# Split first statistics in two stages, copies first in the cross-attention, and grouped statistics in the last attention of a transformer kernel

**Profile.** One profiled execution on the slowest core, in us unless ns is written; L12 is line 12 of the kernel. 1 busy time (PEld: TensorE's weight loads), 2 busy tenths in 40 slices (PEclk: granted clock), 3 DMA queues, 4 the chain that ended last, 5 costly groups with the idle time before them and its releaser, 6 DMA issues. The chain is left out here.

```text
span 2992.4 us, 47092 instructions
## 1 busy us (share of the span) xinstructions
PE 2487.3 (83%) x15892; PEld 1808.3 (60%) x15892; DVE 1767.3 (59%) x4181; ACT 1334.7 (45%) x3308; POOL 838.1 (28%) x777
## 2 busy tenths in 40 slices
PE   4777599999996998798999999797787887547874
PEld 3555356666664776567989999564455555325553
DVE  5666668888885887430000000243699989767884
ACT  2222167777774445332222222132466666536553
POOL 1000056666663444510000000340112121133443
PEclk9999799999997999899999999799899999778875
DMA  3000000101003201611212112430000000010001
GB/s 73 1 0 0 28 30 29 32 28 32 28 23 102 109 29 49 180 44 32 66 59 66 61 62 65 114 85 27 22 15 21 15 21 9 4 42 15 18 11 50
DMA packets 134918, 126.86 MB, mean 42 GB/s; under 512 B 44416, under 2 KB 126151, under 8 KB 133880
## 3 DMA queue, kind: packets, MB, share of 16 engines
q1 hardware_dynamic: 120632, 103.99, 11.7%
q0 software_dynamic: 5760, 12.87, 1.4%
q10 hardware_dynamic: 8384, 8.24, 0.9%
HBM read 82.26 MB, written 40.95 MB: 41 GB/s over the span
## 5 line engine op out<-in xcount | busy, mean ns | idle before, releaser
L1792 DVE COPY ex_y<-ex_ps_y 112x512 f32<-112x512 f32 x40 | 27.7, 692 | 518.5 <-PE ex_ps_y L1759 518.5
L1759 PE MATMUL ex_ps_y<-moe_w,ex_hT 128*112 128x256 f32 x1280 | 282.9, 379 | 0.0
L844 ACT ACTIVATE ca_es<-ca_scores,ca_nm 125x112 f32<-125x112 f32 x1024 | 257.3, 402 | 36.1 <-DVE ca_nm L703 36.1
L1781 ACT ACTIVATE ex_hT<-ex_ps_h 128x448 f32<-128x448 f32 x160 | 86.9, 543 | 407.4 <-PE ex_ps_h L1749 407.4
L1759 PEld LDWEIGHTS ex_ps_y<-moe_w,ex_hT 128*112 128x112 f32 x1280 | 223.3, 177 | 46.7
L1749 PE MATMUL ex_ps_h<-ex_xT,moe_w 128*128 128x224 f32 x1280 | 250.5, 354 | 1.1 <-ACT ex_xT L1773 1.1
L1749 PEld LDWEIGHTS ex_ps_h<-ex_xT,moe_w 128*128 128x128 f32 x1280 | 243.5, 191 | 4.4 <-ACT ex_xT L1773 1.5
L1823 POOL DMA_INDIRECT co_rows<-expert_out,moe_batch_slots x64 | 63.3, 989 | 637.7 <-issue 637.7
L703 DVE TENSOR_REDUCE ca_nm<-ca_scores 125x8 f32<-125x896 f32 x192 | 198.8, 1076 | 59.3 <-PE ca_scores L792 59.1
L905 POOL TENSOR_TENSOR ca_folded<-ca_es 125x896 f32<-125x896 f32 x96 | 200.1, 2084 | 37.7 <-ACT ca_es L844 31.4
L792 PE MATMUL ca_scores<-ca_qm,ca_kT 64*125 64x448 f32 x768 | 180.6, 574 | 4.3 <-ACT ca_es L844 2.1
(11 more groups left out here) (469 smaller groups left out, 5855.5 us busy)
## 6 DMA issues: line engine op xcount, KB each, us to landing
moe_w<-L_ffn_moe_w SPq DMA_DIRECT2D x16, 1024.0 KB, 18.1
ca_ct<-ctx SPq DMA_DIRECT2D x32, 375.0 KB
expert_in<-ma_zeros SPq DMA_DIRECT2D x7, 1280.0 KB
ex_xr<-expert_in SPq DMA_DIRECT2D x40, 224.0 KB, 2.9
expert_out<-ex_y SPq DMA_DIRECT2D x40, 224.0 KB, 2.3
ck_ct<-ctx ACTq DMA_DIRECT2D x16, 375.0 KB
ck_ct<-ctx SPq DMA_DIRECT2D x16, 375.0 KB
lc_cx<-context_by_head SPq DMA_DIRECT2D x64, 64.0 KB
```

The source lines that it names most:

```text
L844: last = nc.scalar.activation(es[:, t, a * S:(a + 1) * S], ps_s[0:TN, 2 * i + h // 4, h % 4 * S:(h % 4 + 1) * S], ACT.Exp, bias=nm[:, t, a ...
L1759: last = nc.tensor.matmul(ps_y[p % 2][0:S, b * D:(b + 1) * D], hT[:, p % 2, f, b * S:(b + 1) * S], w2s[:, p // PER, f], start=f == 0, stop ...
L1781: nc.scalar.activation(hT[:, p % 2, 2 * h:2 * h + 2].rearrange("p f n -> p (f n)"), ps_h[h][:, 0:2 * R2], ACT.Gelu).then_inc(g_done[h], 1)
```

**Timings so far.**

| what | us |
|---|---|
| time, median of 3 runs | 2996.66 |
| lowest and highest run | 2993.74, 2999.67 |
| time of the profiled execution | 2994.26 |
| its span in the profile | 2992.4 |
| PE busy | 2487.3 (83%) |
| DVE busy | 1767.3 (59%) |
| ACT busy | 1334.7 (45%) |
| POOL busy | 838.1 (28%) |

**Computes.**

```python
x = x + _L0_attn_ref(_layernorm(x), ...)              # linear attention, causal, rms norm, gate
x = x + _L0_xattn_ref(_layernorm(x), ctx, ctx, ...)   # cross-attention, 16 heads of 16
x = x + _L0_ffn_ref(_layernorm(x), ...)               # attention and 8 experts
x = x + _L1_attn_ref(_layernorm(x), ...)              # gated recurrence, ternary weights
x = x + _L1_xattn_ref(_layernorm(x), ctx, ...)        # linear cross-attention, 8 heads of 64
x = x + _L1_ffn_ref(_layernorm(x), ...)               # int8 projection

# _L0_xattn_ref
sm = jnp.einsum('nlhd,nshd->nlhs', q, k) / math.sqrt(D)
sm = jax.nn.softmax(sm, axis=1)                       # over the 112 queries
attn = jnp.einsum('nlhs,nshd->nlhd', sm, v).reshape(N, L, H * D)
return attn @ Wo + bo

# _L1_xattn_ref
q = layer_norm(x @ Wq, ln_q_g, ln_q_b)
q = jax.nn.softmax(split(q), axis=-1) * SCALE
k = jax.nn.softmax(split(k), axis=2)
out = jnp.einsum('bhnd,bhde->bhne', q, jnp.einsum('bhnd,bhne->bhde', k, v))
return layer_norm(out, ln_out_g, ln_out_b) @ Wout
```

**Modification.** In the linear attention and the cross-attention the statistics of the first group of four batches are taken and finished, the first unit is normed, and the statistics of the other batches follow. The linear attention loads the first part of x, then the weights, then the other parts of x. In the cross-attention ScalarE copies the transposes before the first exponentials, and GpSimd's list has `normalized(0)` behind `mask_q`. In the last attention the statistics of a step stand together, and the lists of TensorE, ScalarE and GpSimd have another order. In the last projection ScalarE's two functions change places.

```diff
@@ -130,10 +130,21 @@
         ch.link(self.nc.vector.bn_stats(self.st[:, r, :], src))
         ch.link(self.nc.vector.bn_aggr(self.mv[:, r, :], self.st[:, r, :]))
-    def finish(self, ch):
+    def finish(self, ch, lo=0, hi=None):
         nc = self.nc
-        ch.link(nc.vector.tensor_scalar(self.ve[:], self.mv[:, :, 1], self.eps, None, ALU.add))
-        rsqrt(nc, ch, self.rs[:], self.ve[:], self.t[:], self.ti[:])
+        r = slice(lo, hi)
+        ch.link(nc.vector.tensor_scalar(self.ve[:, r], self.mv[:, r, 1], self.eps, None, ALU.add))
+        rsqrt(nc, ch, self.rs[:, r], self.ve[:, r], self.t[:, r], self.ti[:, r])
+
+    def moments(self, ch, lo, hi, src):
+
+        nc = self.nc
+        for r in range(lo, hi):
+            last = nc.vector.bn_stats(self.st[:, r, :], src(r))
+        ch.link(last)
+        for r in range(lo, hi):
+            last = nc.vector.bn_aggr(self.mv[:, r, :], self.st[:, r, :])
+        ch.link(last)
     def apply(self, r, out, src):
         return self.nc.vector.tensor_scalar(out, src, self.mv[:, r, 0:1], self.rs[:, r:r + 1],
@@ -155,11 +166,11 @@
         self.loaded = [sem(f"x_loaded{i}") for i in range(self.parts)] if x_in is not None else None
         self.stored = sem("x_stored") if x_out is not None else None
-    def load(self, eng, x_in):
+    def load(self, eng, x_in, parts=None):
         per = NB // self.parts
         if not self.loaded:
             return
-        for i in range(self.parts):
+        for i in parts or range(self.parts):
             eng.dma_start(self.x[:, i * per:(i + 1) * per],
                           x_in[i * per:(i + 1) * per].rearrange("b s n -> s b n")).then_inc(self.loaded[i], 16)
@@ -169,13 +180,19 @@
         if self.have_stats:
             self.have_stats = False
             return
+        self.stats_of(eng, ch, 0, NB)
+
+    def stats_of(self, eng, ch, lo, hi):
+
+        per = NB // self.parts
         def row(b):
             if self.loaded and b % per == 0:
                 eng.wait_ge(self.loaded[b // per], 16)
             return self.x[:, b]
-        self.norm.stats(ch, row)
+        self.norm.moments(ch, lo, hi, row)
+        self.norm.finish(ch, lo, hi)
     def batch(self, b, count=1):
@@ -310,7 +327,7 @@
         o_done, oT_done, sq_done, g_done, ss_done, ssc_done, y_done, r_done = (
             sem(m) for m in ("o_done", "oT_done", "sq_done", "g_done", "ss_done", "ssc_done", "y_done", "r_done"))
         x2_done = two("x2_done")
-        chain = sem("chain")
+        chain, halves = sem("chain"), sem("halves")
         block = own.enter_context(nc.Block())
@@ -326,7 +343,7 @@
         @block.sync
         def _(sp):
-            rows.load(sp, x_in)
+            rows.load(sp, x_in, [0])
             for m in "qkuvo":
                 sp.dma_start(wt[m][:], w["W" + m].rearrange("(c p) n -> p c n", p=P)).then_inc(weights, 16)
             for m in "qku":
@@ -337,6 +354,7 @@
             for m in "vo":
                 for b in range(2):
                     sp.dma_start(bvo[m][:, b], w["b" + m].rearrange("(a n) -> a n", a=1).to_broadcast([S, D])).then_inc(weights, 16)
+            rows.load(sp, x_in, range(1, rows.parts))
@@ -365,14 +383,22 @@
         @block.vector
         def _(dve):
             ch = Chain(dve, chain)
-            rows.stats(dve, ch)
+            first = NB // rows.parts
+            rows.stats_of(dve, ch, 0, first)
+            for b in range(2):
+                last = rows.normed(b, xn[:, b])
+            last.then_inc(xn_done, 1)
             dve.wait_ge(weights, 16 * 13)
             ch.link(nc.vector.tensor_scalar(half_bu[:], bias["u"][:], 0.5, None, ALU.mult))
-            ch.link(nc.vector.tensor_scalar(half_scale[:], scale[:], 0.5, None, ALU.mult))
+            nc.vector.tensor_scalar(half_scale[:], scale[:], 0.5, None, ALU.mult).then_inc(halves, 1)
+            dve.wait_ge(halves, 1)
+            rows.stats_of(dve, ch, first, NB)
             def norm(k, p):
+                if isinstance(k, int) and item(k, p) == 0:
+                    return
                 after(k, p, dve, t_done)
                 rows.normed(2 * item(k, p), xn[:, 0])
                 rows.normed(2 * item(k, p) + 1, xn[:, 1]).then_inc(xn_done, 1)
@@ -585,6 +611,7 @@
                 nc.scalar.activation(sq[:], oT[:], ACT.Square).then_inc(sq_done, 1)
             act.wait_ge(weights, 16 * 13)
+            act.wait_ge(halves, 1)
             exp_q = exp(e_q, ps_q, bias["q"], q_done, eq_done, eluq_done)
             exp_k = exp(e_k, ps_k, bias["k"], k_done, ek_done, eluk_done)
             pipeline(act, UN, [(copy_t, 0), (exp_q, 0), (squares, 1), (exp_k, 0), (gates, 0), (values, 0)])
@@ -679,11 +706,16 @@
         @block.vector
         def _(dve):
             ch = Chain(dve, chain)
+            first = NB // rows.parts
+            rows.stats_of(dve, ch, 0, first)
+            rows.normed(0, xn[:]).then_inc(xn_done, 1)
             dve.wait_ge(weights, 16 * 8)
             nc.vector.tensor_scalar(bias["q"][:], bias["q"][:], DH ** -0.5, None, ALU.mult).then_inc(bias_scaled, 1)
-            rows.stats(dve, ch)
+            rows.stats_of(dve, ch, first, NB)
             def norm(k, p):
+                if isinstance(k, int) and n(k, p) == 0:
+                    return
                 after(k, p, dve, t_done)
                 rows.normed(n(k, p), xn[:]).then_inc(xn_done, 1)
@@ -871,7 +903,7 @@
                     last = nc.scalar.activation(kT[:, p, o], bank[:, 0:T], ACT.Identity, bias=bias["k"][:, o:o + 1])
                 last.then_inc(kT_done, 1)
-            pipeline(act, NB, [(exps, 2), (copy_t, 1), (exps_at(1), 2), (copy_kq, 1), (copy_a, 3), (exps_at(2), 2)])
+            pipeline(act, NB, [(copy_t, 1), (exps, 2), (exps_at(1), 2), (copy_kq, 1), (copy_a, 3), (exps_at(2), 2)])
         @block.gpsimd
         def _(g):
@@ -919,7 +951,7 @@
                     last.then_inc(vn_done[t], 1)
                 return fn
-            pipeline(g, NB, [(fold(2), 3), (normalized(2), 3), (fold(0), 2), (normalized(0), 2), (biased, 2), (fold(1), 2), (mask_q, 1),
+            pipeline(g, NB, [(fold(2), 3), (normalized(2), 3), (fold(0), 2), (biased, 2), (fold(1), 2), (mask_q, 1), (normalized(0), 2),
                             (normalized(1), 2)])
@@ -2494,29 +2526,35 @@
             ch.link(V.memset(ns.mv[:], 1.0))
             ch.link(V.memset(last.part[:], 0.0))
-            def stats(column, src, s_in, lag):
-                def fn(k, p):
-                    ch.begin()
-                    if s_in is not None:
-                        got(k, p, dve, s_in)
-                    if n(k, p) + lag > 0:
-                        dve.wait_ge(m["shift_done"], n(k, p) + lag)
+            queries_of = lambda p, b: ps_q[b][0:S, :]
+            outputs_of = lambda p, b: ps_o[b][0:S, :]
+            row_of = lambda p, b: rows.x[:, 2 * p + b]
+
+            def norms(step):
+
+                ch.begin()
+                columns = []
+                for s, lag, column, src in ((None, 0, 4, row_of), ("y_done", 7, 6, row_of), ("o_done", 5, 2, outputs_of),
+                                            ("q_done", 2, 0, queries_of)):
+                    p = step - lag
+                    if not 0 <= p < UN:
+                        continue
+                    if s is not None:
+                        dve.wait_ge(m[s], p + 1)
                     for b in range(2):
                         end = V.bn_stats(ns.st[:, column + b], src(p, b))
-                    ch.link(end)
-                    for b in range(2):
-                        end = V.bn_aggr(ns.mv[:, column + b], ns.st[:, column + b])
-                    ch.link(end)
-                return fn
-
-            def norms(step):
-
-                ch.begin()
+                        columns.append(column + b)
+                ch.link(end)
+                for column in columns:
+                    end = V.bn_aggr(ns.mv[:, column], ns.st[:, column])
+                ch.link(end)
                 for s, back in (("xn_done", 1), ("q1_done", 3), ("on_done", 6), ("h_done", 8)):
                     if step >= back:
                         dve.wait_ge(m[s], min(step - back + 1, UN))
                 ns.finish(ch)
                 V.scalar_tensor_tensor(shift[:], ns.mv[:, :, 0], -1.0, ns.rs[:], ALU.mult, ALU.mult).then_inc(m["shift_done"], 1)
+                if step + 1 < UN + 7:
+                    dve.wait_ge(m["shift_done"], step + 1)
             def opening(k, p):
                 norms(n(k, p))
@@ -2551,12 +2589,7 @@
                 x = rows.x[:, 2 * p:2 * p + 2]
                 V.tensor_tensor(x, ps_y[0:S, :].rearrange("s (b n) -> s b n", b=2), x, ALU.add).then_inc(m["y_done"], 1)
-            queries_of = lambda p, b: ps_q[b][0:S, :]
-            outputs_of = lambda p, b: ps_o[b][0:S, :]
-            row_of = lambda p, b: rows.x[:, 2 * p + b]
-            pipeline(dve, UN, [(stats(4, row_of, None, 0), 0), (stats(6, row_of, "y_done", 7), 7), (stats(2, outputs_of, "o_done", 5), 5),
```

(13 more changed lines are left out.)

**After the run.** Faster: a run takes 2.2% less time than it did.

The changed kernel took 2929.81 us in the median (2927.38 to 2939.28, 4 runs) against 2998.16 us before (2993.74 to 3000.24, 4 runs). The ratio is 0.9777, with a 95% interval of 0.9758 to 0.9795: 68 us less, where 34 were forecast.

The account below looks back on a forecast made before the run. TensorE was taken as the limit in the steady cross-attention and last attention, waiting on VectorE's statistics at the cross-attention's opening. Terms -11.3 - 16 - 6 - 1 - 1 + 1 = -34 us, from 2996.66 to about 2962 us, range 2948 to 2974.

Parts of the forecast that it names:

- the reorder of TensorE's list: Last attention: x transposes moved behind output_t fall into TensorE's second wait for ScalarE; about 0.4 us per step, 6 us saved.
- Grouped statistics: Last attention: VectorE shortened by about 1 us per step, mostly off the path; 1 us saved in all.
- Opening of the cross-attention: Cross-attention start: TensorE's 11.3 us wait for statistics nearly all goes; remaining statistics, about 14 us, fit beside first projections.
- Steady cross-attention: Over 32 units: TensorE's 0.53 us wait per unit for the copy of the transposes goes; 16 us saved.
- Linear attention: Its opening: weights come early, but the rest of x lands late and its statistics delay the first unit; 1 us lost.
- Last projection: Last projection: only its first units move; 1 us saved.
- later exponentials in the cross-attention: Rival: exponentials 1.1 us late lengthen all 32 units, +36 us against 18 saved, 3014 us; any slower result 0.03.

**Why the prediction was wrong in size.**

**The cause of the surprise.** The kernel became 68 us faster and not 34 because of TensorE's clock in the last attention. I had counted 7 us there; the stage went from 316.9 to 281.7 us, 35.2 us less. Before, TensorE fell to 1.2 GHz in every full step but the first, at the end of a stretch in which short groups of transposes stood around two waits for ScalarE's copies, 1.64 and 1.68 us (the granted clock was 0.50 from 2742 to 2748 us and 1.00 on either side). The output projection behind them then took 5.95 us; after the change it takes 3.62, at 2.4 GHz, and the mean granted clock rose from 0.80 to 0.98. Useless matmuls put into these two waits of the kernel before, with no other edit, made it 25 us faster, at a clock of 1.00: the cause is how busy TensorE is in that stretch, and not the schedule. The runs do not tell whether it is the sum of the waits that counts or the whole stretch of transposes and waits up to the projection: both were shorter where the clock held (2.94 and 5.2 us) than before (3.32 and 6.0). The Trainium skill, page TensorE: Matmul & The Clock Gate, section A second HAM failure mode: psum-queue depth-cycling, tells of a related case in another kernel, where the engine "micro-idles between MM groups frequently enough that HAM oscillates" (HAM is its name for the unit that sets the clock). The traces agree in kind: TensorE alternates between the two levels though no wait of a full step is longer than 1.7 us. The rule at the head of the section HAM oscillation, on the same page of the Trainium skill, speaks of longer gaps, and these traces show the clock falling without one.

**The step that failed.** I priced the reorder of TensorE's list by the time that the moved transposes take, about 0.4 us in each of 16 steps. At equal clock that is right: two steps with the useless matmuls lasted 14.25 us, the changed kernel's last 13.87. But the trace before had 0.98 us for four transposes right behind the wait where others took 0.57, and 5.95 us for the projection, in stretches with a granted clock near 0.81. I took these durations as given, though the change shortened the waits ahead of them. At full clock the same work lasts 2.8 us less per step, seven times the forecast. The clock alone keeps 1.6 us of that (steps of 15.5 us with the useless matmuls); the rest came only with the other lists, as VectorE was the next limit.

**One list was not enough.** I credited the gain of the reorder to TensorE's new list, with the transposes of x behind the first ones of the outputs. With TensorE's old list put back alone in the changed kernel 32 us are lost (2961.78 us); the new list used alone in the kernel before brings nothing (2997.76 us, ratio 0.9996), since ScalarE's old list then has the copy of x's transposes ahead of the second copy of the outputs, and TensorE's wait grows from 1.68 to 2.12 us. Both lists together bring 18 to 20 us (2977.95 us). The rest of the step, 1.6 us, fits GpSimd's new order: with the old one two small operations of VectorE run beside GpSimd's and take 0.73 and 1.20 us in place of 0.17 each. This was read from the traces and not run by itself.

**Filling and draining.** Beside the 6 us of the reorder I had 1 us for the grouped statistics in the last attention and nothing for the other lists. With TensorE's list put back, the stage was still 6.8 us shorter than before, at steps of equal length in the middle: the other edits together act where the pipeline fills and drains. Which of them does it was not run.

**Grouped statistics: right.** I held them mostly off the path. With the statistics in four groups again the kernel took 2932.72 us, which can't be told from 2929.81.

**Opening of the cross-attention: right.** The wait of 11.3 us for all statistics was forecast to go; the traces give 11.5 us. The other statistics, forecast at 14 us, take 13.9 (from 360.35 us to the next normed batch at 374.24) and stand beside work that does not need them.

**Steady cross-attention: right.** I had 16 us from TensorE's wait of 0.53 us per unit for ScalarE's copy of the transposes; the units went from 17.01 to 16.42 us and the stage from 527.4 to 508.5. With ScalarE's old order put back it took 528.7 us again. The fear that the exponentials, now later, would hold the scores back did not come true: in the unit read they start at 609.69 us and are over, at 611.48, before ScalarE's next wait ends at 612.10.

**Linear attention: right in kind.** The weights came 8.9 us earlier and the first unit went on 1.2 us later (38.18 for 36.95), as the rest of x landed late; I had counted 1 us. The traces end this stage 4.6 us later in the pair shown, but the traces of four kernels with the new code end it between 321.0 and 326.0 us (mean 323.4) and four with the old between 321.1 and 323.3 (mean 322.1), which fits a loss of about 1.2 us and no more.

**Last projection: too small to see.** I counted 1 us for the exchange of ScalarE's two functions there. From its first product to the end of the span it took 44.0 us before and 44.1 after; a gain ahead of its first product would lie in the stage before it.

**The range.** 2948 to 2974 us rests on durations at a fixed clock; its one priced rival, later exponentials in the cross-attention, lay on the slow side. A reorder that fills TensorE's waits in a stretch with a clock of 0.81 has a second outcome, some 2 us per step for one projection alone, and it stood neither in the sum nor in the range.

**What to carry to other kernels.**

Where the granted clock of a stage lies below 1, compare durations of the same instruction within a step: what runs at half rate shows where the clock falls, and what the waits ahead of it are worth. Price a reorder of TensorE's work with both clocks, and check it with a few useless matmuls in the wait before any schedule is rewritten; then see which engine is the limit at full clock. And when work moves on one engine's list, move what reads it on the other engine's list as well: one that stands ahead of the moved work's reader turns the filled wait into a longer one.

**What the runs showed of the hardware that was not expected.**

- The clock falls with waits of 1.64 and 1.68 us in a stretch of short transposes (mean 0.80) and holds mostly with 1.64 and 1.30 us (0.98 in the changed kernel: between 2686 and 2827 us nine steps last 13.87 or 13.88 us and one, in which it falls, 15.55; 0.94 where only TensorE's and ScalarE's lists were new). It holds at 1.00 with these waits filled, though a wait of 1.01 us stands elsewhere in the step.
- The same useless matmuls that lengthen TensorE's busy time from 113.42 to 133.06 us in a stretch of 140 us shorten the kernel by 25 us.
- A VectorE operation on 8 columns that takes 0.17 us by itself took 1.20 us beside an addition of GpSimd and ended with it (2769.30 + 1.20 and 2769.20 + 1.28 us). The one before it took 0.73 us and ended with GpSimd's addition before (2768.54 + 0.73 and 2766.90 + 2.35 us). The Trainium skill, page SBUF — State Buffer, section SBUF: two separate sides, has a port pair that GpSimd and some operations of VectorE share, and whichever starts first holds it for its whole instruction. The trace agrees, as both small operations were over only when GpSimd's were.
